# A decoder layer on one core: mask copies in DRAM, three load slots, another order of the loads

**Trace summary.** How to read it: one execution, slowest core, us unless ns; L and a number is a source line. 1 busy time by engine, 2 the same in 40 slices (tenths; PEclk the granted TensorE clock), 3 DMA queues, 4 the chain that set the end, 5 groups by cost and what they waited for, 6 DMA issues and landing times.

```text
span 265.3 us, 3034 instructions
## 1 busy us (share of the span) xinstructions
PE 151.0 (57%) x880; PEld 127.9 (48%) x880; DVE 147.2 (55%) x383; ACT 120.9 (46%) x281; POOL 99.1 (37%) x95
## 2 busy tenths in 40 slices
PE   1276326374759396686929386946099965153000
PEld 0144315272739295666928375936087864142000
DVE  1487315173646275464826264836079754667993
ACT  0402204051717264918544527649037996477300
POOL 3038042516271538182626084462265312530000
PEclk9999858686867777959786868899659999755555
DMA  5557694959496839698885979598620000002565
GB/s 158 151 190 20 40 204 34 156 55 144 61 113 58 159 91 116 131 77 144 50 163 33 149 51 164 61 99 118 73 42 0 0 1 2 0 0 79 179 196 179
DMA packets 28695, 24.83 MB, mean 94 GB/s; under 512 B 9735, under 2 KB 22791, under 8 KB 28679
## 3 DMA queue, kind: packets, MB, share of 16 engines
q1 hardware_dynamic: 27104, 24.21, 62.0%
q10 hardware_dynamic: 1575, 0.43, 0.7%
HBM read 20.38 MB, written 4.25 MB: 93 GB/s over the span
## 4 chain that ended last, share of the span: by engine, by line
DMA 55%; DVE 13%; issue 9%; ACT 8%; PE 5%; SPq 4%; ACTq 2%; POOL 1%; DVEq 1%
DMA roots<-rstd 55%; ACT xn L482 3%; DVE gate L683 2%; SPq L269 2%; DVE rstd L573 2%; PE wide L853 2%; SPq L295 1%; DVE gate L691 1%; DVE att L599 1%; DVE refining L571 1%; PE wide L869 1%; ACT gate L475 1%; DVE refining L569 1%; ACT probs L453 1%; DVEq L42 1%
## 5 line engine op out<-in xcount | busy, mean ns | idle before, releaser
L606 DVE BATCH_NORM_STATS2 bn<-xs 128x6 f32<-128x256 f32 x96 | 36.0, 420 | 73.2 <-DMA xs<-in_x 52.3
L805 PE MATMUL h_ps<-xTs,w_inT 128*128 128x512 f32 x32 | 28.9, 1000 | 60.3 <-POOL xTs L341 60.3
L341 POOL TENSOR_TENSOR xTs<-xT_in,root_all 128x512 f32<-128x512 f32 x14 | 17.7, 1262 | 98.6 <-issue 98.6
L805 PEld LDWEIGHTS h_ps<-xTs,w_inT 128*128 128x128 f32 x32 | 7.3, 283 | 62.8 <-POOL xTs L341 62.8
L429 ACT ACTIVATE log_var<-bn,eps_col 128x12 f32<-128x12 f32 (+2 forms) x22 | 6.8, 307 | 67.1 <-DVE bn L606 67.1
L853 PEld LDWEIGHTS wide<-c_mapped,probsT 120*128 120x128 f32 x128 | 26.1, 286 | 15.3 <-issue 10.9
L482 ACT ACTIVATE xn<-xs,shift,rstd 128x128 f32<-128x128 f32 x64 | 26.3, 483 | 6.8 <-DVE shift L575 6.7
L853 PE MATMUL wide<-c_mapped,probsT 120*128 120x129 f32 x128 | 26.5, 375 | 3.0 <-ACT probsT L462 2.9
L377 POOL TENSOR_TENSOR xs<-att,xs 128x512 f32<-128x512 f32 x16 | 20.2, 1266 | 15.0 <-ACT att L490 15.0
L453 ACT ACTIVATE probs<-s_ps,negmax,rstd 128x120 f32<-128x120 f32 x64 | 23.6, 459 | 3.3 <-DVE negmax L638 3.3
L361 POOL TENSOR_TENSOR xs<-xs,bias 128x512 f32<-128x512 f32 x16 | 20.3, 1268 | 13.0 <-DVE bias L545 13.0
(11 more groups left out here) (74 smaller groups left out, 259.4 us busy)
## 6 DMA issues: line engine op xcount, KB each, us to landing
xs<-in_x SPq DMA_DIRECT2D x16, 256.0 KB, 5.3
xT_in<-in_xT SPq DMA_DIRECT2D x16, 256.0 KB, 8.9
out<-gate SPq DMA_DIRECT2D x8, 512.0 KB, 3.5
cT_in<-in_cT SPq DMA_DIRECT2D x16, 240.0 KB, 11.0
mask_all<-masks SPq DMA_DIRECT2D x16, 240.0 KB, 11.0
root_all<-roots SPq DMA_DIRECT2D x14, 256.0 KB, 4.6
roots<-rstd SPq DMA_DIRECT2D x14, 2.0 KB, 11.4
w_in_raw<-in_w_inT ACTq DMA_DIRECT2D x1, 64.0 KB, 3.2
```

What stands on the lines that cost most here:

```text
L606: last = nc.vector.bn_stats(pair, xs[:, g, j:j + 2].rearrange("p j d -> p d j"))
L805: nc.tensor.matmul(flat(h_ps[:]), w_inT[:], flat(xTs[:, g % U]), start=True, stop=True).then_inc(h_done, 1)
```

**Old kernel.**

| | before |
|---|---|
| time, median of 3 runs | 268.55 us (267.23 to 275.41) |
| time of the profiled execution | 267.12 us |
| its span | 265.3 us |
| busy: PE, DVE, ACT, POOL | 151.0, 147.2, 120.9, 99.1 us |
| share of the chain of waits in the DMA `roots<-rstd` | 55% |
| SyncE's wait for that DMA in front of `load_roots` (L294) | 87.4 us in 14 waits |
| SyncE's wait for `xTs` in front of `load_turned` (L274) | 43.1 us in 12 waits |
| VectorE idle in front of `bn<-xs` (L606) until a DMA into `xs` landed | 52.3 us |
| mean granted clock of TensorE | 0.784 |
| start and duration of ScalarE's table load | 6.33 us, 1.28 us |

**Computes.**

```python
def layernorm(x): return (x - mean(x)) / sqrt(var(x) + 1e-5)

# 1. linear recurrence over the tokens
h = layernorm(x) @ w_in.T + b_in
state = sigmoid(a) * state + b * h_t            # y_t, token by token
x = x + y @ w_out.T + b_out
# 2. cross attention with a masked context
s = (layernorm(x) @ context.T) * mask
p = softmax(s) * mask
x = x + relu(((p / (sum(p) + 1e-13)) @ context) @ map_W.T + map_b)
# 3. feed forward for the 96 of 128 tokens with the highest router score
n = layernorm(x)
g = gelu(n @ w_block)                            # where the score n @ w_router is in the top 96
x = x + where(selected, g, n)
```

**Change tried.**

- The float mask is written to DRAM 16 times, and each copy is read by 8 partitions. The loads of context and mask are two functions now.
- `xT_in`, `root_all`, `cT_in` and `mask_all` have three slots (`UL = 3`) and not two. The loads wait for the group three back.
- SyncE's order in a step was tokens(g+1), store_roots(g), context and mask(g), turned(g+1), load_roots(g). It is now store_roots(g), tokens(g+1), context(g), mask(g), turned(g+1), load_roots(g).
- ScalarE issues two DMAs in front of its table load and not eleven; two more come right behind it, the others are issued by SyncE.
- GpSimd adds the bias two steps later, and some small operations of the start have moved.

```diff
+UL = 3
+COPIES = 16
...
-        xT_in = sb("xT_in", [P, U, J, S])
-        root_all = sb("root_all", [P, U, J, S])
+        xT_in = sb("xT_in", [P, UL, J, S])
+        root_all = sb("root_all", [P, UL, J, S])
...
             def store_mask():
                 sp.wait_ge(mask_cast, 1)
-                sp.dma_start(masks, mask_nat[:]).then_inc(mask_stored, 16)
+                sp.dma_start(masks.rearrange("c b q -> b c q"), mask_nat[:].unsqueeze(1).broadcast_to([B, COPIES, Q])).then_inc(mask_stored, 16)
...
             def load_turned(g):
                 if has(g):
-                    wait_slot(sp, xTs_ready, g)
-                    sp.dma_start(xT_in[:, g % U], xT[g]).then_inc(xT_loaded[g % U], 16)
+                    wait_slot(sp, xTs_ready, g, UL)
+                    sp.dma_start(xT_in[:, g % UL], xT[g]).then_inc(xT_loaded[g % UL], 16)
...
+            def load_mask_rows(g):
+                if has(g):
+                    wait_slot(sp, masked_ready, g, UL)
                     if g == 0:
                         sp.wait_ge(mask_stored, 16)
-                    sp.dma_start(cT_in[:, g % U], cT[g]).then_inc(cT_loaded[g % U], 16)
-                    sp.dma_start(mask_all[:, g % U], masks[J * g:J * (g + 1)].unsqueeze(0).broadcast_to([P, J, Q])
-                                 ).then_inc(mask_loaded[g % U], 16)
+                    rows = masks[:, J * g:J * (g + 1)].rearrange("c b q -> c (b q)").unsqueeze(1)
+                    sp.dma_start(mask_all[:, g % UL], rows.broadcast_to([COPIES, P // COPIES, J * Q])
+                                 ).then_inc(mask_loaded[g % UL], 16)
...
             load_tokens(0)
             load_mask()
             load_turned(0)
             load_tokens(1)
+            load_bias()
             load_turned(1)
             store_mask()
             load_context(0)
-            for kk in range(2, LAST + 1):
-                load_tokens(kk)
-                store_roots(kk - 1)
-                load_context(kk - 1)
-                load_turned(kk)
-                load_roots(kk - 1)
+            load_map()
+            load_mask_rows(0)
+            load_tokens(2)
+            load_context(1)
+            load_mask_rows(1)
+            load_turned(2)
+            for g in range(2, NG):
+                store_roots(g)
+                load_tokens(g + 1)
+                load_context(g)
+                load_mask_rows(g)
+                load_turned(g + 1)
+                load_roots(g)
+                if g == 2:
+                    load_rest()
...
-                add_bias(kk)
+                add_bias(kk - 2)
...
             act.dma_start(w_in_raw[:], w_inT_dram).then_inc(w_in_loaded, 16)
             act.dma_start(cols[:, 0:1], a.rearrange("(d o) -> d o", o=1)).then_inc(a_loaded, 16)
+            nc.scalar.preload_act_table_set("natural_log_exp_and_others")
+            act.dma_start(cols[:, 1:2], b.rearrange("(d o) -> d o", o=1)).then_inc(b_loaded, 16)
             act.dma_start(cols[:, 2:3], b_in.rearrange("(d o) -> d o", o=1)).then_inc(b_in_loaded, 16)
...
-            nc.scalar.preload_act_table_set("natural_log_exp_and_others")
...
-    masks = nc.dram_tensor("masks", mask_BxS2_ik0.shape, F32).ap()
+    masks = nc.dram_tensor("masks", (COPIES, B, Q), F32).ap()
```

More of the change, by code:

```diff
@@ L75, in decoder_layer @@
         mask_turned_int = sb("mask_turned_int", [Q, B], I32)
-        xT_in = sb("xT_in", [P, U, J, S])
-        root_all = sb("root_all", [P, U, J, S])
+        xT_in = sb("xT_in", [P, UL, J, S])
+        root_all = sb("root_all", [P, UL, J, S])
         xTs = sb("xTs", [P, U, J, S])
-        cT_in = sb("cT_in", [P, U, J, Q])
-        mask_all = sb("mask_all", [P, U, J, Q])
+        cT_in = sb("cT_in", [P, UL, J, Q])
+        mask_all = sb("mask_all", [P, UL, J, Q])
         c_masked = sb("c_masked", [P, U, J, Q])
@@ L154, in decoder_layer @@
         columns_made = sem("columns_made")
[L156 to L161, removed]
+        x_loaded = [sem(f"x_loaded{s}") for s in range(UL)]
+        xT_loaded = [sem(f"xT_loaded{s}") for s in range(UL)]
+        cT_loaded = [sem(f"cT_loaded{s}") for s in range(UL)]
+        mask_loaded = [sem(f"mask_loaded{s}") for s in range(UL)]
+        root_stored = [sem(f"root_stored{s}") for s in range(UL)]
+        root_loaded = [sem(f"root_loaded{s}") for s in range(UL)]
         bn1_done = sem("bn1_done")
@@ L214, in has, with landed @@
             return 0 <= g < NG
-        def landed(g):
-            return 16 * (g // U + 1)
+        def landed(g, first=0):
+            return 16 * len(range(g % UL, g + 1, UL)) - 16 * len(range(g % UL, first, UL))
         def wait_group(eng, signal, g):
@@ L263, in store_mask, with load_bias @@
                 sp.wait_ge(mask_cast, 1)
-                sp.dma_start(masks, mask_nat[:]).then_inc(mask_stored, 16)
+                sp.dma_start(masks.rearrange("c b q -> b c q"), mask_nat[:].unsqueeze(1).broadcast_to([B, COPIES, Q])).then_inc(mask_stored, 16)
+            def load_bias():
+                sp.dma_start(w_outT[:], w_outT_dram).then_inc(w_out_loaded, 16)
+                sp.dma_start(bout_all[:], b_out.rearrange("(o d) -> o d", o=1).broadcast_to([P, D])).then_inc(bout_loaded, 16)
@@ new lines, in load_map, with load_rest @@
+            def load_map():
+                sp.dma_start(mapWT[:], map_WT).then_inc(map_loaded, 16)
+                sp.dma_start(mask_turned_int[:], maskT_dram).then_inc(mask_columns_loaded, 16)
+            def load_rest():
+                sp.dma_start(mapb_all[:], map_b.rearrange("(o d) -> o d", o=1).broadcast_to([P, D])).then_inc(mapb_loaded, 16)
+                sp.dma_start(block_in[:, 0:D], w_block).then_inc(block_loaded, 16)
+                sp.dma_start(block_in[:, D:D + 1], w_router.rearrange("(d o) -> d o", o=1)).then_inc(block_loaded, 16)
@@ L266, in load_tokens @@
             def load_tokens(g):
                 if has(g):
-                    wait_slot(sp, bn1_done, g)
-                    sp.dma_start(xs[:, g], x[g]).then_inc(x_loaded[g % U], 16)
+                    wait_slot(sp, bn1_done, g, UL)
+                    sp.dma_start(xs[:, g], x[g]).then_inc(x_loaded[g % UL], 16)
             def load_turned(g):
                 if has(g):
-                    wait_slot(sp, xTs_ready, g)
-                    sp.dma_start(xT_in[:, g % U], xT[g]).then_inc(xT_loaded[g % U], 16)
+                    wait_slot(sp, xTs_ready, g, UL)
@@ L276, in load_context @@
+                    sp.dma_start(xT_in[:, g % UL], xT[g]).then_inc(xT_loaded[g % UL], 16)
             def load_context(g):
                 if has(g):
-                    wait_slot(sp, masked_ready, g)
+                    wait_slot(sp, masked_ready, g, UL)
+                    sp.dma_start(cT_in[:, g % UL], cT[g]).then_inc(cT_loaded[g % UL], 16)
+            def load_mask_rows(g):
+                if has(g):
+                    wait_slot(sp, masked_ready, g, UL)
                     if g == 0:
@@ L288, in store_roots @@
                     sp.dma_start(roots[g].rearrange("j t -> t j"), stat(rstd, g, LN1), allow_slow_non_contiguous=True
-                                 ).then_inc(root_stored[g % U], 16)
+                                 ).then_inc(root_stored[g % UL], 16)
             def load_roots(g):
                 if has(g) and g >= DIRECT:
-                    wait_slot(sp, xTs_ready, g)
-                    sp.wait_ge(root_stored[g % U], landed(g) - 16 * (DIRECT // U))
-                    sp.dma_start(root_all[:, g % U], roots[g].unsqueeze(0).broadcast_to([P, J, S])).then_inc(root_loaded[g % U], 16)
+                    wait_slot(sp, xTs_ready, g, UL)
+                    sp.wait_ge(root_stored[g % UL], landed(g, DIRECT))
+                    sp.dma_start(root_all[:, g % UL], roots[g].unsqueeze(0).broadcast_to([P, J, S])).then_inc(root_loaded[g % UL], 16)
             load_tokens(0)
@@ L337, in scale_turned @@
                     return
-                pool.wait_ge(xT_loaded[g % U], landed(g))
-                pool.wait_ge(root_loaded[g % U], landed(g) - 16 * (DIRECT // U))
+                pool.wait_ge(xT_loaded[g % UL], landed(g))
+                pool.wait_ge(root_loaded[g % UL], landed(g, DIRECT))
                 wait_slot(pool, h_done, g)
-                nc.gpsimd.tensor_tensor(flat(xTs[:, g % U]), flat(xT_in[:, g % U]), flat(root_all[:, g % U]),
+                nc.gpsimd.tensor_tensor(flat(xTs[:, g % U]), flat(xT_in[:, g % UL]), flat(root_all[:, g % UL]),
                                         ALU.mult).then_inc(xTs_ready, 1)
@@ L346, in mask_context @@
                     return
-                pool.wait_ge(cT_loaded[g % U], landed(g))
-                pool.wait_ge(mask_loaded[g % U], landed(g))
+                pool.wait_ge(cT_loaded[g % UL], landed(g))
+                pool.wait_ge(mask_loaded[g % UL], landed(g))
                 wait_slot(pool, scores_done, g)
                 wait_slot(pool, mapped_done, g)
```

(17 more changed lines are left out.)

**Forecast.** SyncE's loop of storing the roots, waiting and loading them back was taken as the bound. 13 steps, each 2.6 us longer, add 34 us and the start gives back 1: 268.5 + 34 - 1 = 302 us, range 254 to 316.

**Effect.** Change in run time: +24.0%.

| | before | after |
|---|---|---|
| time, median | 270.6 us (267.23 to 275.41, 4 runs) | 332.23 us (329.89 to 334.69, 4 runs) |
| time of the profiled execution | 267.12 us | 330.25 us |
| its span | 265.3 us | 328.5 us |
| issue of the first and of the last root store | 20.10, 182.88 us | 18.85, 247.62 us |
| one step, from root store to root store (mean of 13) | 12.52 us | 17.60 us |

The ratio of after to before is 1.240, with a 95% interval of 1.220 to 1.261. It compares fast runs alone: two of the four executions of the kernel before, with 272.65 and 275.41 us, fell in the chip's slower state, so the two medians of the table give a smaller quotient.

The account below looks back on a forecast made before the run.

Parts of the forecast that it names:

- the reason that was forecast: In SyncE's loop, tokens of group g+1 issued behind the root store land late, and the next store needs them: 34 us more.
- the tokens land 0.7 us behind the store: In each new step, after about 9.7 us for the store, 0.7 us pass until the tokens behind it have landed.
- the forecast step of 15.4 us: New loop: 9.7 for the store, 0.7 and 5.5 sum to 15.9 us, taken as 15.4 because some waits hide.
- VectorE's 5.5 us: VectorE's work from the arrival of a group's tokens to its rstd, 5.5 us, which can't begin before the tokens land.
- The step before: One step of the old loop on SyncE: 12.8 us, from 11 steps between the first and twelfth root loads.
- Start and drain: The earlier table load gives back at most some 3 us; the drain behind the last group keeps its length.
- The mask copies: Copies of the mask in DRAM bring nothing, since the mask's load lands when the context's does.
- The strongest way to the other side: Small writes hold nothing back: tokens land after 5 us, each step is 1.2 us shorter, about 250 us; faster 0.29.

**Why the prediction was right in its direction and too small.**

The kernel became slower for the reason that was forecast, but by 62 us and not by 33, and the time lies above the stated range.

- **The main cause.** The change issues the token load of the next group behind the root store, where it used to stand in front. That store is 512 writes of 4 bytes; the tokens behind it landed after 12.1 us and not after 5.3. The statistics of these tokens are needed for the next root store, so a step is now one such load plus VectorE's work: 17.60 us and not 12.52, over 13 steps 66 us. Exchanging the two lines back, with all else of the change kept, gave 267.57 us, ratio to before 1.001; the exchange alone in the kernel before gave 332.88 us in one run. Where the same store was written in 128 pieces of 16 bytes, the changed order took 236.0 us, in one run.
- **The step that was mis-sized: the tokens land 0.7 us behind the store.** The prediction gave a step 9.7 us for a store with nothing in front of it, 0.7 us until the tokens behind it have landed, and then VectorE's work. Over the 13 steps the store took 10.5 us on average (9.3 to 9.9 us in the first seven, 10.9 to 12.3 us in the next six). The tokens landed 12.34 us after their own issue and 12.8 us after the store's: 2.2 us behind the store, and 3.0 us in the first seven steps. The two terms, 10.4 us together, measured 12.8 us, and that is more than the 2.2 us by which the forecast step of 15.4 us was too short.
- **Where the 0.7 us went wrong.** The sum of 9.7 and 0.7 us joined two cases of the kernel before. In 13 of its 14 steps a root load, nearly always with a token load, stood right in front of the store: the store took 10.2 to 13.9 us, and the context behind it landed at most 1.0 us after it, 11.9 us on average after the store's issue. Only the first store, at 20.10 us, had nothing in front: it took 9.7 us, but the context behind it landed 12.1 us after its own issue, 3.5 us after the store and 13.2 us after the store's issue. The prediction took the store from the one case and the wait behind it from the other; neither gives 10.4 us. The new loop issues a store when the loads before it have landed, or all but landed, so its steps are of the second kind. In six of the 13 the store took longer and the wait behind it was shorter, 1.3 us on average, with the tokens no earlier for it.
- **The bytes** differ in the same way. Of these lines, the first two are the issue of that first store and of the context behind it. The other two are from the step of the kernel before whose store was issued at 96.38 us and landed at 108.2:

```profile
20.10 0.39 SPq L288 DMA_DIRECT2D roots<-rstd  x1
21.23 0.34 SPq L281 DMA_DIRECT2D cT_in<-in_cT  x1
...
99.00:100.00 1.00, 0.96 (x9) 0.77 (x8) 0.32 (x1) 1.00 (x3) 0.00 (x0) 1.00 0.96 344
100.00:101.00 1.00, 0.00 (x0) 0.00 (x0) 0.00 (x0) 1.00 (x4) 0.31 (x1) 1.00 1.15 348
```

  Between 96 and 102 us 1.1 MB moved, and at most 0.8 MB of that was for the loads in front of the store. So at least 0.3 MB from behind it had moved 6 us before it landed. In the kernel after, most of the bytes moved only once the store had landed. A load in front is what the steps of the first kind have in common; whether it makes the difference was not tested alone.
- **VectorE's 5.5 us** from the arrival of tokens to the next store was 4.8 us on average. The prediction had expected that some of it would hide, and had taken the whole step as 15.4 us and not the summed 15.9, so this term was right. The sum with measured terms is 0.42 us from the issue of the store to that of the tokens, 12.34 and 4.84: 17.6 us.
- **The step before** was taken as 12.8 us, from the first eleven steps between root loads; over all 13 steps between stores it was 12.52. That is 0.3 us of the missing 2.5 us of each step.
- **Start and drain.** "At most some 3 us" from the earlier table load: the first store came 1.25 us earlier. The drain was said to keep its length and was 1.5 us shorter.
- **The mask copies** were said to bring nothing. With copies, slots and start together, and only the order undone, the time was that of before, so together they brought nothing that can be measured here. Each alone was not run.
- **The strongest way to the other side,** 250 us if small writes held nothing back, was given a chance of 0.29. Exchanging the order alone in the kernel before, which then took 332.88 us beside 268.41, rules it out. Its condition was nearly met by another change: with the store in 16-byte pieces the tokens landed after 4.5 us, and the kernel took 236.0 us. With the tokens loaded a step further ahead, five steps in a row took 11.15 us on average, but later three root loads took 9.8 to 11.4 us and the total was 270.39 us.

The Trainium skill, "DMA: Bandwidth & Descriptors", section "Queues, rings and completion order", says that each DMA engine consumes its descriptors in ring order, and that a completion signal lands only after every earlier write from that engine. The traces agree with the second: in the kernel before, no context load landed ahead of the store that it stood behind, though in the step above bytes from behind the store had moved 6 us earlier. That rule alone doesn't give the kernel after, where most of the bytes, and not only the signals, came once the store had landed. Why they moved early in the one and late in the other, the runs don't show.

**What to carry to other kernels.**

In a queue, ask of each load what stands in front of it and who waits for it. A store of many tiny scattered pieces is a wall: put the loads that the next step needs in front of it, or a whole step ahead. Better, take the wall down: laying 2 KB out so that a partition writes one piece was worth more than every order that was tried. And size a load behind such a wall from a step that is like the new one. Here, with other loads right in front of the store, what stood behind it landed mostly within 0.4 us of it; with nothing in front, 0.6 to 3.6 us after it. The kernel before had one step of the second kind, and the median over all steps hid it.

**What the runs showed of the hardware.**

- A store of 2 KB in 512 pieces of 4 bytes took 9.7 us with nothing in front of it; in 128 pieces of 16 bytes the median was 2.1 us. While the small pieces were written in the kernel after, the 16 DMA engines moved mostly 20 to 60 GB/s or nothing, and then mostly 250 to 330 GB/s for 2 to 3 us, from 0 to 2 us after the store had landed.
- The Trainium skill, "DMA: Bandwidth & Descriptors", section "Rules for kernel authors", says that a last dimension that isn't contiguous becomes one descriptor for each element and is to be rearranged. The packets agree: 384 fewer for each store once the 4 values of a partition lay together.
- A root load issued just in front of such a store mostly landed in 4 to 7 us, but in some steps in 10 to 11 us: three times in the kernel with the tokens a step ahead, twice in the one with the tokens in front again (10.1 and 9.6 us), and before once, with 8.4 us, for the load at 182.50 us, the only one with no token load between it and the store. Why some are caught stays open.
- With 17.6 us steps TensorE stood still longer, and its granted clock was at 1.2 GHz in more of the span (mean 0.727 of full speed and not 0.784). Little of the loss can come from that: PE is 4% of the chain of waits.
